# Graph attention: one exponential of the larger exponent in place of the larger of two exponentials

**Trace summary.** One profiled execution on the slowest core, in us unless ns is written; L12 is line 12 of the kernel. 1 busy time (PEld: TensorE's weight loads), 2 busy tenths in 40 slices (PEclk: granted clock), 3 DMA queues, 4 the chain that ended last, 5 costly groups with the idle time before them and its releaser, 6 DMA issues.

```text
span 5524.2 us, 98878 instructions
## 1 busy us (share of the span) xinstructions
PE 4296.5 (78%) x35974; PEld 3768.8 (68%) x35974; DVE 4051.3 (73%) x6352; ACT 2779.6 (50%) x3925; POOL 2163.4 (39%) x2116
## 2 busy tenths in 40 slices
PE   4388888888888888888738578888887848889884
PEld 2266666766666667666636478888876638888884
DVE  4266666666666666666449589999987949999997
ACT  1033333333333333333320089999972029999996
POOL 4766666666666666666530300011120030011111
PEclk7688888888888888888869799999998969999997
DMA  4366666666666666666616412122213612222221
GB/s 137 109 178 192 178 188 177 190 177 184 182 189 179 188 178 192 184 184 181 186 53 230 131 41 60 60 66 65 61 55 122 230 50 57 64 63 62 62 61 49
DMA packets 764481, 717.53 MB, mean 130 GB/s; under 512 B 97095, under 2 KB 632703, under 8 KB 764152
## 3 DMA queue, kind: packets, MB, share of 16 engines
q10 hardware_dynamic: 383138, 309.51, 20.6%
q1 hardware_dynamic: 313078, 268.87, 16.1%
q0 software_dynamic: 67936, 135.03, 8.1%
HBM read 536.76 MB, written 176.36 MB: 129 GB/s over the span
## 4 chain that ended last, share of the span: by engine, by line
PE 31%; issue 27%; DVE 24%; another core or an unknown queue 8%; ACT 6%; ACTq 1%; POOL 1%; DMA 0%; DVEq 0%; SPq 0%; POOLq 0%
DVE ring_b L1278 13%; PE ps L1483 11%; DVE work L1267 6%; PE ps L1446 6%; PE ps L1456 5%; PE ps L1445 3%; PE ps L1466 2%; DVE tab_flat L1090 2%; ACT work L814 1%; ACT ring_a L722 1%; ACT work L811 1%; PE ps L1611 1%; POOL P_compact L579 1%; ACTq L683 1%
## 5 line engine op out<-in xcount | busy, mean ns | idle before, releaser
L558 POOL DMA_INDIRECT ring_a<-Q_table,late x1563 | 1648.0, 1054 | 862.2 <-issue 399.3
L1611 PE MATMUL ps<-tab_flat,ring_b 128*128 128x129 f32 x12152 | 1493.0, 281 | 70.2 <-DVE ring_b L1278 67.7
L1611 PEld LDWEIGHTS ps<-tab_flat,ring_b 128*128 128x128 f32 x12152 | 1427.5, 195 | 113.8 <-DVE ring_b L1278 111.5
L1483 PEld LDWEIGHTS ps<-work,tab_flat 128*128 128x128 bf16 x7936 | 787.8, 143 | 507.3 <-issue 493.9
L1483 PE MATMUL ps<-work,tab_flat 128*128 128x49 bf16 x7936 | 900.1, 273 | 246.0 <-issue 149.0
L1063 DVE TENSOR_TENSOR_SCAN work<-ring_b,work,ps 128x512 f32<-128x512 bf16 x391 | 498.5, 1275 | 710.9 <-remote 307.1
L1267 DVE TENSOR_TENSOR work<-work 128x1024 f32<-128x1024 f32 (+1 forms) x784 | 931.2, 1188 | 117.5 <-ACT work L814 113.9
L811 ACT ACTIVATE work<-work,scores 128x1024 f32<-128x1024 f32 (+1 forms) x784 | 879.5, 1122 | 134.7 <-DVE ring_b L1278 109.8
L722 ACT ACTIVATE ring_a<-ps 128x490 uint8<-128x490 f32 x806 | 467.8, 593 | 927.7 <-remote 464.4
L1278 DVE SCALAR_TENSOR_TENSOR ring_b<-work,ring_a 128x1024 f32<-128x1024 f32 (+1 forms) x784 | 929.1, 1185 | 2.5 <-PE ps L1611 2.3
L814 ACT ACTIVATE work<-work,slope_src 128x1024 f32<-128x1024 f32 (+1 forms) x784 | 868.1, 1107 | 0.0
(11 more groups left out here) (247 smaller groups left out, 4728.8 us busy)
## 6 DMA issues: line engine op xcount, KB each, us to landing
work<-low_rows SPq DMA_DIRECT2D x312, 320.0 KB, 3.7
ring_b<-rank_rows ACTq DMA_DIRECT2D x194, 512.0 KB
run_max<-tab_flat ACTq DMA_DIRECT2D x194, 512.0 KB
ring_a<-counts SPq DMA_DIRECT2D x98, 896.0 KB, 5.0
work<-P_compact SPq DMA_DIRECT2D x787, 64.0 KB
work<-P_compact ACTq DMA_DIRECT2D x776, 64.0 KB
counts<-ring_a ACTq DMA_DIRECT2D x62, 784.0 KB
ring_a<-Q_table,late POOLq DMA_INDIRECT x1563
```

The source lines that it names most:

```text
L558: pool.indirect_dma_start(out=q_ring[:, g % RING, j - j0, :], out_offset=None, in_=Q_table, in_offset=bass.IndirectOffsetOnAxis(ap=srcT_i[ ...
L1483: m = tensor.matmul(bank[:, k * NB:(k + 1) * NB], lhsT=hot_rows[:, hot_slot[b], :, k], rhs=hot_cols[:, hot_slot[b], :, k], start=True, sto ...
L1611: m = tensor.matmul(sums_of(tau), lhsT=a_ring[:, u % RINGA, (tau - a) * P:(tau - a + 1) * P], rhs=tab[:, h, 0:F + 1], start=(h == 0 and (t ...
```

**Timings so far.**

- time, median of 3 (lowest, highest): 5519.82 us (5518.09, 5522.98)
- profiled execution, its span: 5525.43 us, 5524.2 us
- busy share of the span: PE, DVE, ACT, POOL: 78%, 73%, 50%, 39%
- 4600 to 5000 us (attention, layer 2): busy us of PE, DVE, ACT: 353.97, 397.05, 371.02
- granted TensorE clock there, and from 3200 to 3600 us: 0.97, 0.98
- DVE from 3200 to 3600 us (attention, layer 1): busy us: 398.64
- small DVE instructions (128x128) from 4600 to 5000 us: 71: L1288 24, L1291 23, L1259 24
- where L1288 and L1291 stand in a row: start to start: 0.26 us

**Task.**

```python
# 6250 nodes of 128 features, 200000 edges sorted by dst
x = layernorm(x + edge_network(x))          # not touched
# x + relu(gat(relu(gat(x)))), then a layernorm; one gat layer, with a loop edge at every node:
h = x @ W
e = (h @ att_src)[src] + (h @ att_dst)[dst]
e = where(e > 0, e, 0.2 * e)
m = segment_max(e, dst)
ex = exp(e - m[dst])
denom = segment_sum(ex, dst)
out = segment_sum((ex / denom[dst])[:, None] * h[src], dst) + bias
```

**Modification.** VectorE adds 0.8 of the source's score (a column, one number a partition) to the first row and takes the larger of that and the second row, in one instruction; ScalarE makes one exponential of the result, in place in e_ring, with 0.2 of the score as bias. VectorE's first pass now comes ahead of the exponential and runs two units ahead of the masking; f_ring goes.

```diff
-        slope_src = sb("slope_src", [P, NB])
+        slope_src, steep_src = sb("slope_src", [P, NB]), sb("steep_src", [P, NB])
...
                 def exponents(u):
-                    if h == 0:
-                        scalar.wait_ge(window_copied, 4 * (layer * NS + i + 1))
-                    if layer or u >= 3:
-                        scalar.wait_ge(masked, unit0 + max(u - 2, 0))
-                    scalar.activation(e_ring[:, u % 3, 0:n], x_rows[:, i % 2, 0:n], ACT.Exp, bias=scores[:, h, 0:1])
-                    if u >= 2:
-                        scalar.wait_ge(weighed, unit0 + u - 1)
-                    scalar.activation(f_ring[:, u % 2, 0:n], y_rows[:, i % 2, 0:n], ACT.Exp, bias=slope_src[:, h:h + 1]).then_inc(exped, 1)
+                    scalar.wait_ge(weighed, unit0 + u + 1)
+                    scalar.activation(e_ring[:, u % 3, 0:n], e_ring[:, u % 3, 0:n], ACT.Exp, bias=slope_src[:, h:h + 1]).then_inc(exped, 1)
...
+                vector.tensor_scalar(steep_src[:, :], a_src, 1.0 - SLOPE, None, ALU.mult).then_inc(dve.up(), 1)
...
                 def weigh(u):
-                    vector.wait_ge(exped, unit0 + u + 1)
-                    vector.tensor_tensor(e_ring[:, u % 3, 0:n], e_ring[:, u % 3, 0:n], f_ring[:, u % 2, 0:n], ALU.max).then_inc(weighed, 1)
+                    if h == 0:
+                        vector.wait_ge(window_copied, 4 * (layer * NS + i + 1))
+                    if u >= 3:
+                        vector.wait_ge(masked, unit0 + u - 2)
+                    vector.scalar_tensor_tensor(out=e_ring[:, u % 3, 0:n], in0=x_rows[:, i % 2, 0:n], scalar=steep_src[:, h:h + 1],
+                                                in1=y_rows[:, i % 2, 0:n], op0=ALU.add, op1=ALU.max).then_inc(weighed, 1)
...
                 def mask(u):
-                    vector.wait_ge(weighed, unit0 + u + 1)
+                    vector.wait_ge(exped, unit0 + u + 1)
...
                 weigh(0)
+                weigh(1)
                 for u in range(UNITS):
-                    if u + 1 < UNITS:
-                        weigh(u + 1)
+                    if u + 2 < UNITS:
+                        weigh(u + 2)
                     mask(u)
```

More of the change, by code:

```diff
@@ L248, in edge_network @@
         e_ring = work[:, 4 * FD:7 * FD].rearrange("p (s e) -> p s e", s=3)
-        f_ring = work[:, 7 * FD:9 * FD].rearrange("p (s e) -> p s e", s=2)
         a_ring = ring_b[:, 0:RINGA * FD].rearrange("p (s e) -> p s e", s=RINGA)
@@ L800, in copy_round @@
                     if k == 2 and i >= 2:
-                        scalar.wait_ge(exped, unit0 + (i - 1) * NB)
+                        scalar.wait_ge(weighed, unit0 + (i - 1) * NB)
                     scalar.activation((x_rows, y_rows)[which][:, i % 2, a * P:e * P], ps[6][:, 0:(e - a) * P], ACT.Copy).then_inc(window_copied, 1)
@@ L1263, in weigh @@
                 def weigh(u):
-                    i = u // NB
+                    i, h = divmod(u, NB)
                     n = (supers[i][1] - supers[i][0]) * P
-                    vector.wait_ge(exped, unit0 + u + 1)
-                    vector.tensor_tensor(e_ring[:, u % 3, 0:n], e_ring[:, u % 3, 0:n], f_ring[:, u % 2, 0:n], ALU.max).then_inc(weighed, 1)
+                    if h == 0:
[4 more added lines that the diff above has]
+                                                in1=y_rows[:, i % 2, 0:n], op0=ALU.add, op1=ALU.max).then_inc(weighed, 1)
                 def mask(u):
```

**After the run.** Slower: a run takes 1.8% more time than it did.

The changed kernel takes 5621.75 us (median of 8 runs, 5609.91 to 5637.1) against 5521.4 us before (8 runs, 5510.66 to 5537.27): 1.0178 times as long, 95% interval 1.0157 to 1.0198. That is slower by about 0.0178 x 5521 = 98 us. Its profiled execution took 5594.84 us, with a span of 5593.5 us.

The account below looks back on a forecast made before the run. VectorE was taken to pace both attention stretches: 1.22 + 0.04 + (1.22 + 0.06 - 0.09) = 2.45 us a unit against 2.32, over 784 units 102 us, hence about 95 with small instructions; 5615 us, range 5570 to 5660.

Parts of the forecast that it names:

- Halving ScalarE's exponentials: Attention units: ScalarE loses one exponential of two, about 1.13 us; not the limit, so worth at most 0.06 us a unit.
- The column: First VectorE pass of each unit: its scalar, now a column in memory, costs about 60 ns.
- The wait for the masking just ahead: First VectorE pass waits for unit u-1's masking to free its e_ring slot: 0.09 us overlap lost, plus 0.036 us wait.
- The late starts of the kernel before: Larger-of-two before the change waits for the second exponential: most of 0.06 us between 2.26 and 2.32 us a unit.
- the way to the other side: Column and wait cost nothing, ScalarE waits vanish: 2.26 us a unit, 47 us less, 5473 us; faster by over 0.2% 0.10.
- TensorE's clock: TensorE, its work per unit unchanged, follows VectorE, perhaps at a slightly lower clock; no size given.

**Why the prediction was right, and where it was not.**

The forecast was 5615 us, slower; 5621.75 us was measured, against 5521.4 us before. The main cause of the 98 us is that VectorE, which paced both attention layers at 99% busy, needs 2.45 us for a unit of work instead of about 2.32, over 784 units. The two attention layers together, from the first VectorE pass to the end of the last masking, took 1854 us in the profile before and 1956 us after. Two things make the unit longer, and taking away each one alone showed it: with a fourth buffer slot, so that the first pass no longer waits for the masking just ahead of it, the loss fell from 1.78% to 0.21% of the time; with a constant in place of the column, from 1.78% to 0.62%.

- **Halving ScalarE's exponentials buys nothing.** The forecast gave it at most 0.06 us a unit, because VectorE was busy 397.05 of 400 us. ScalarE's busy time fell from 2779.6 to 2005.4 us, and in the attention it now waits 208.6 of 400 us for VectorE. With a second exponential put back, its result unread, the kernel took 1.0150 times the time before (1.0121 to 1.0179), no more than without it (1.0178). The gain went into ScalarE's idle time.
- **The column costs about 60 ns an instruction.** The forecast took this from instructions of other sizes. The same pass over 1024 elements takes 1221 ns without a column, 1283 with it, and 1223 in the changed kernel with a constant. 784 x 0.062 = 49 us; with the constant the attention took 1905 us, 51 less than in the changed kernel, and the whole kernel some 64 us less by the ratios.
- **The wait for the masking just ahead costs the overlap.** The forecast put 0.09 us of lost overlap and 0.04 us until the wait is released. Start to start the masking and the next pass are 1.13 us apart before, 1.25 to 1.26 in the changed kernel, 1.14 with the fourth slot: 0.12 us. Less where small instructions stand between, this is some 784 x 0.12 x 0.8 = 75 us; with the fourth slot the attention took 1878 us, 78 less, and the whole kernel some 87 us less by the ratios.
- **The late starts of the kernel before were sized too high.** The forecast took two undisturbed steps as 2.26 us, and so 0.06 us a unit as the first pass starting late behind the second exponential. With neither cost a unit takes 2.28 us where nothing holds VectorE, against 2.32 before: 784 x 0.04 = 31 us. The attention times agree: the two costs, 78 + 51 = 129 us, are 27 us more than the 102 us lost, so about that much was saved. The times of the whole kernel would make it about 50 us (87 + 64 less 98), but their intervals are some 15 us wide on either side of each of the two. The late starts went when the pass was put ahead of the exponential, and not with ScalarE's load: the restored second exponential left the attention at 1957 us.
- **The step that failed: the way to the other side.** The forecast said that if the wait and the column cost nothing, a unit would take 2.26 us and the kernel 47 us less than before. With both taken away a unit does take 2.28 us undisturbed, yet the kernel took 1.0061 times the time before (1.0041 to 1.0082), some 34 us more. Issuing one of GpSimd's gathers (indirect loads of rows) took over 3.3 us in no kernel with either cost alone, and as much as 16.5 us here; the stores behind them in the queue came late, and VectorE waited for TensorE up to 9.1 us at a time. The forecast itself did not rest on this step, as the changed kernel has both costs.
- **TensorE's clock** was named as a possible small loss. The granted clock from 4700 to 5100 us is 0.97, as it was from 4600 to 5000 us before: no effect that the profile shows.

Two statements of the Trainium skill bear on this. The page "Vector Engine (DVE) Microarchitecture Reference", section 5.2, has a fixed cost of about 75 ns an instruction, after overlap, beside 1.0417 ns a column; an estimate from these figures is 1142 ns for 1024 columns, and the trace agrees with 1.13 to 1.14 us start to start. The page "VectorE: DVE Perf Modes", section "The DRAIN you can't avoid", says that the next instruction does not start until the pipe is empty, but that one that is not held starts earlier, and reports a chain of copies in which a semaphore after each cost nothing extra. The trace agrees with the earlier start: without a wait on the instruction just ahead the next one starts 0.09 us before the end of the last. On the semaphore it differs: with that wait the next one starts 0.04 us after the end, and the measurement decides.

**What to carry to other kernels.**

Before taking work from an engine, look at which engine paces the stretch. ScalarE at 93% beside VectorE at 99% was not the limit here, and what its relief added to VectorE counted in full. When an order is turned round, check what each wait on the pacing engine now refers to: a buffer whose slot is freed by the instruction just ahead cost the overlap of the two, and one more slot gave that back (1.0178 to 1.0021 of the time before). A scalar from memory in place of a constant was not free either, 62 ns here, and counts once per instruction.

**What the runs showed that was not expected.**

GpSimd's gathers were held up for some 10 us at a time in one kernel alone: the one without the wait (by a fourth buffer slot) and without the column (by a constant). Most of the long gathers there ended when VectorE came to two small instructions (L1286, L1289) that read one input from PSUM and take a column: the first gather, from 4889.21 us, ended at 4899.55, the second, from 4899.86, at 4911.39. Each is 0.92 to 0.95 us after the start of the first small instruction, and an undisturbed gather takes 0.94. VectorE's timeline there, with L1264 as the first pass and L1276 as the masking:

```profile
4897.47 1.21 DVE L1276 SCALAR_TENSOR_TENSOR ring_b<-work,ring_a 128x1024 f32<-128x1024 f32 x1
4898.60 0.34 DVE L1286 SCALAR_TENSOR_TENSOR ring_b<-ps,v_target,tri 128x128 f32<-128x128 f32 x1
4898.86 0.33 DVE L1289 SCALAR_TENSOR_TENSOR ring_b<-ps,v_target,last_col 128x128 f32<-128x128 f32 x1
...
4909.34 1.21 DVE L1276 SCALAR_TENSOR_TENSOR ring_b<-work,ring_a 128x1024 f32<-128x1024 f32 x1
4910.47 0.34 DVE L1286 SCALAR_TENSOR_TENSOR ring_b<-ps,v_target,tri 128x128 f32<-128x128 f32 x1
4910.73 0.33 DVE L1289 SCALAR_TENSOR_TENSOR ring_b<-ps,v_target,last_col 128x128 f32<-128x128 f32 x1
```

All the instructions between have two inputs in SBUF and follow each other with an overlap. The overlap by itself does not keep a gather out. In the kernel with the fourth slot and the column the same two instructions overlap as well, and a gather came in at the start of the pass with the column (VectorE, then GpSimd):

```profile
4905.41 1.21 DVE L1276 SCALAR_TENSOR_TENSOR ring_b<-work,ring_a 128x1024 f32<-128x1024 f32 x1
4906.54 1.27 DVE L1264 SCALAR_TENSOR_TENSOR work<-work,steep_src 128x1024 f32<-128x1024 f32 x1
...
4905.47 2.00 POOL L590 DMA_INDIRECT late<-run_rows,last_i  x1 [0.30 <-issue]
```

That gather ended at 4907.47 us, 0.93 after the pass began, and the longest from 4500 to 5450 us in that kernel was 3233 ns. In the kernel before, where the larger-of-two has no column and often overlaps the masking too, the longest there was 2009 ns; with the wait and a constant, which leaves a gap of about 0.04 us in every unit, it was 1981 ns. The Trainium skill, page "SBUF — State Buffer", section "Who interferes with whom", says that a VectorE instruction with two SBUF inputs contends with a GpSimd instruction that reads SBUF. The trace agrees in that the gather shown, which takes its row numbers from last_i in SBUF, took 2.00 us in place of 0.94 beside such instructions, and shows further that with two overlapping instructions of one kind and without a column GpSimd got no turn for some 10 us. What in the other kernels lets the gather in, a gap, the column or the change of the operation, was not tried by itself and stays open.
